# Recommendation model on Trainium2: which rows of a table are split before they are summed, and in what order the row blocks are summed

## The chip, the cores and the metric

The kernel runs on all 8 cores of one Trainium2 chip. Each core takes 256 of the 2048 samples and does the whole model for them, and the cores don't speak with each other. The metric is the device time of the slowest core in microseconds (us). TensorE (PE) multiplies matrices, VectorE (DVE) and ScalarE (ACT) work elementwise, GpSimd (POOL) issues gathers, and SyncE (SP) issues the other transfers.

## The reference

There are 26 embedding tables of 12500 rows with 64 float32 numbers each. For each sample and table 50 rows, given by index, are summed. The 26 sums and the output of a small two-layer network on the dense features stand side by side and go through two more layers.

```
pooled   = vmap(lambda tbl, idx: take(tbl, idx, axis=0).sum(axis=1))(emb_tables, sparse_features)
features = concatenate([dense_x, pooled.transpose(1, 0, 2).reshape(B, -1)], axis=1)
y        = relu(relu(features @ w1.T + b1) @ w2.T + b2)
```

## The kernel before, in words

**Counting in place of gathering.** For 24 of the tables nothing is gathered. A table lies in SBUF as 128 partitions of 98 rows each (`raw`). For each sample the kernel makes a matrix of counts, 128 x 98, that says how often each row is asked for, and the sum of the rows is then a product of counts and table: for each of the 98 rows of a partition one product of 128x64 table numbers by 128x256 counts, all into one accumulator `acc`. The other two tables are gathered on POOL, and VectorE adds what lands (`bag_part`, line 639).

**Steps.** The samples are worked in pairs, 8 pairs to a chunk, so a table has 16 chunks, and the kernel runs in steps of one chunk. In the text `k` is the step's number in its table, 0 to 15. In step k:

- TensorE counts chunk k of table t+1 (`count_chunk`, line 386: 8 products of one-hot matrices into one of two PSUM slots). It waits there for the slot to be emptied, which ScalarE did two steps earlier (lines 382 and 383), and in every fourth step for VectorE's one-hots (line 381).
- TensorE then sums one block of 7 rows of table t (`sum_rows`, lines 391 to 414). There are 14 blocks, summed in steps 1 to 14; n is the place of a block in that order. Steps 15 and 0 have no block.
- In steps 1 and 2 TensorE also multiplies the finished sums of table t-1 by the next layer's weights (`add_hidden`, line 453).
- ScalarE takes the slot of the chunk out of PSUM into `counts` (`take_counts`, line 554), and so frees it.

**Two forms of a row.** Most rows are split into two parts in the short form fp32r, a rounded one that ScalarE makes (`round_piece`, line 524, into `planes`) and the rest that VectorE subtracts (`take_rest`, line 624). The two lie side by side as 128 columns, and a row is then one product with 128 columns of weights (line 408). Rows that are not split are used as they are, in full float32, with 64 columns of weights (line 412); the even rows go to one half of `acc` and the odd ones to the other. Each such row stands in the trace as two matmuls, so a block of 7 rows has 14.

**Pieces.** A table comes in four pieces by transfer: before, three pieces of 4 blocks each, which are split, and one of 2 blocks (14 rows), the last, which is summed raw. `planes` holds two split pieces.

**The order around the change** is written out by hand. ScalarE rounds a piece before the take of the step that stands 4 before the piece's first block is due (`piece_due`, ACT_LEAD = 4): before, ahead of the takes of k = 13, 1 and 5. VectorE works in rounds of 4 steps: low one-hots, high one-hots (line 598), the weighting of half of them (line 617), and after rounds 0, 1 and 2 of each table the rest of a piece. It may be up to two rounds ahead of TensorE. SP issues the pieces' loads in the order of the pieces; a split piece waits until the same piece of the table before is split (line 295), the raw piece until the table before is summed (line 293). Each engine works strictly in the written order.

**The end.** After the last count TensorE sums the last table with nothing between the blocks, and the last layers follow.

Of the kernel before, what the change touches and what calls it, by code (L numbers as in the profile page):

```python
# [19 lines left out]
F32R = mybir.dt.float32r  # L20
# [12 lines left out]
NS = NT - GATHERED  # L33


LOW = -(-NV // P)
# [6 lines left out]
ROW_BLOCK = 7  # L43
ROW_BLOCKS = LOW // ROW_BLOCK
# [1 line left out]

PIECE = 4 * ROW_BLOCK
PIECES = -(-LOW // PIECE)  # L50
SPLITS = PIECES - 1

PAIRS = NB // 2
HALF = 64
# [9 lines left out]
CHUNKS = PAIRS // CP  # L64
# [10 lines left out]
LATE = 1  # L75
# [5 lines left out]
FIRST_HIDDEN = DENSE_LAST + 8  # L81
DENSE_PIECE = PIECES - 2

# [16 lines left out]

def place(k):

    return (k + ROW_BLOCKS) % CHUNKS


def rows_of(m):

    first = m % PIECES * PIECE
    return first, min(PIECE, LOW - first)


def split_piece(s):

    return PIECES * (s // SPLITS) + s % SPLITS


def blocks_through(m):

    first, rows = rows_of(m)
    return ROW_BLOCKS * (m // PIECES) + (first + rows) // ROW_BLOCK  # L120


def piece_due(m):

    return CHUNKS * (m // PIECES + 1) + LATE + rows_of(m)[0] // ROW_BLOCK


def unit_step(g):
# [21 lines left out]
def build():  # L150
# [20 lines left out]
    with ExitStack() as ctx:  # L171
        def sb(name, shape, dt):
            return ctx.enter_context(nc.sbuf_tensor(name, shape, dt))

        def sem(name):
            return ctx.enter_context(nc.semaphore(name))

        raw = sb("raw", [P, LOW, D], F32)
        planes = sb("planes", [P, RING, PIECE, PLANES, D], F32)
        counts = sb("counts", [P, CHUNKS, ROW_BLOCK, CHUNKS, CC], F32)  # L180
# [39 lines left out]
        rows_summed = sem("rows_summed")  # L220
# [23 lines left out]

        x_t = w1[:, :, :].rearrange("p a o -> p (a o)").rearrange("p (b n) -> p b n", b=4)
        late_rows = raw[:, rows_of(DENSE_PIECE)[0]:, :].rearrange("p l d -> p (l d)")
        dw1 = [late_rows[:, b * DI:(b + 1) * DI] for b in range(4)]
        dw2 = late_rows[:, 4 * DI:4 * DI + 4 * D].rearrange("p (b o) -> p b o", b=4)
# [11 lines left out]
        def stored(t, k):  # L260

            if t % 2 == 0:
                return counts[:, 0:ROW_BLOCKS, :, place(k), :]
            return counts[:, place(k), :, 0:ROW_BLOCKS, :].rearrange("p r a n -> p a r n")

        def counted_row(t, a, r):

            return counts[:, a, r, :, :] if t % 2 == 0 else counts[:, :, r, a, :]

        def feature_rows(f):  # L270

            return PLANES * D if f[0] == "counted" else D
# [9 lines left out]
        @block.sync  # L282
        def _(sp):
            def load_idx(i):
                if i >= 1:
                    sp.wait_ge(digits_set, 2 * IDX_TABLES * i)
                sp.dma_start(idx[0:IDX_ROWS, :, :], pair_idx[i]).then_inc(idx_loaded, 16)

            def load_piece(m):
                first, rows = rows_of(m)  # L290
                t, q = divmod(m, PIECES)
                if t >= 1 and q == SPLITS:
                    sp.wait_ge(rows_summed, ROW_BLOCKS * t)
                elif t >= 1:
                    sp.wait_ge(piece_split, SPLITS * (t - 1) + q + 1)
                elif q >= DENSE_PIECE:
                    sp.wait_ge(dense_product, 5)
                sp.dma_start(raw[:, first:first + rows, :],
                             tables[m // PIECES].rearrange("(p l) d -> p l d", l=LOW)[:, first:first + rows, :]) \
                  .then_inc(piece_loaded[q], 16)  # L300

            def load_weights(n):
                if n >= W_RING:
                    sp.wait_ge(hidden_added, n - W_RING + 1)
                else:
                    sp.wait_ge(dense_product, 4)
                kind, i = order[n]
                rows = feature_rows(order[n])
                src = ow1_counted[i] if kind == "counted" else ow1_gathered[D * (i // UNITS):D * (i // UNITS + 1), :]
                sp.dma_start(w1[0:rows, n % W_RING, :], src).then_inc(w_loaded[n % W_RING], 16)  # L310

            load_idx(0)
            sp.wait_ge(dense_loaded, 16 * 5)
            weights = 0
            for m in range(PIECES_ALL):
                t, q = divmod(m, PIECES)
                while weights < len(order) and t >= 1 and \
                        (weights < W_RING or features[order[weights - W_RING]] + 2 < piece_due(m - PIECES)):
                    load_weights(weights)
                    weights += 1  # L320
                load_piece(m)
                if q == 0 and t % IDX_TABLES == 0 and t // IDX_TABLES + 1 < IDX_LOADS:
                    load_idx(t // IDX_TABLES + 1)
                if m == DENSE_PIECE:
                    sp.dma_start(w_ends[0:D + 1, :], ow1_first).then_inc(first_w_loaded, 16)
                    sp.dma_start(ob2[:, :], ob2_in).then_inc(last_w_loaded, 16)
                if (t, q) == (2, 0):
                    sp.wait_ge(first_hidden_added, 1)
                    sp.dma_start(w_ends[:, :], ow2_in).then_inc(last_w_loaded, 16)
            for n in range(weights, len(order)):  # L330
                load_weights(n)
            sp.wait_ge(final_step, 2 * UNITS + 1)
            sp.dma_start(out.rearrange("(k p) a -> k (p a)", p=P), y_rows[:, :]).then_inc(y_stored, 16)
            sp.wait_ge(y_stored, 16)
# [41 lines left out]
        def _(pe):  # L376
# [11 lines left out]
                                     hot_low[0:K1, r % HOTS, pair // 2, :, pair % 2], start=True, stop=True)  # L388
                last.then_inc(slot_filled, 1)

            def sum_rows(t, a):


                if a == 0 and t == NS - 1:
                    pe.wait_ge(slot_emptied, CHUNKS * (t + 1))
                if a == 0 and t >= 1:
                    pe.wait_ge(sums_copied, t)
                q, first = divmod(a * ROW_BLOCK, PIECE)
                m = PIECES * t + q
                split = SPLITS * t + q  # L400
                if first == 0 and q < SPLITS:
                    pe.wait_ge(piece_split, split + 1)
                elif first == 0:
                    pe.wait_ge(piece_loaded[q], 16 * (t + 1))
                for r in range(ROW_BLOCK):
                    row = a * ROW_BLOCK + r
                    if q < SPLITS:
                        mm = pe.matmul(acc[:, 0:NB], planes[:, split % RING, first + r, :, :].rearrange("p s d -> p (s d)").bitcast(F32R),  # L408
                                       counted_row(t, a, r).bitcast(F32R), start=(row == 0), stop=False)
                    else:  # L410
                        half = row % 2
                        mm = pe.matmul(acc[half * D:(half + 1) * D, 0:NB], raw[:, row, :], counted_row(t, a, r),  # L412
                                       start=False, stop=(row >= LOW - 2))
                mm.then_inc(rows_summed, 1)

            def dense_product_of(o, b):
# [57 lines left out]
            for step in range(STEPS):  # L474
# [9 lines left out]
                t, a = divmod(step - LATE, CHUNKS)  # L484
# [12 lines left out]
        def _(act):  # L497
# [19 lines left out]
            def round_piece(n):  # L517

                m = split_piece(n)
                first, rows = rows_of(m)  # L520
                act.wait_ge(piece_loaded[m % PIECES], 16 * (m // PIECES + 1))
                if n >= RING:
                    act.wait_ge(rows_summed, blocks_through(split_piece(n - RING)))
                act.activation(planes[:, n % RING, 0:rows, 0, :].bitcast(F32R), raw[:, first:first + rows, :], ACT.Copy) \  # L524
                    .then_inc(piece_rounded, 1)
# [19 lines left out]
            def take_counts(step):  # L545

                t, k = divmod(step, CHUNKS)
                assert place(k) >= ROW_BLOCKS or LATE + place(k) < k  # L550
                act.wait_ge(slot_filled, step + 1)
                src = slots[:, step % SLOTS, :].bitcast(U8).rearrange("p (i l s) -> p l i s", i=CP, s=4)[:, 0:LOW, :, 0:2] \
                    .rearrange("p (a r) i s -> p a r i s", r=ROW_BLOCK)
                act.activation(stored(t, k).bitcast(F32R).rearrange("p a r (i s) -> p a r i s", s=2), src, ACT.Copy) \  # L554
                    .then_inc(slot_emptied, 1)
# [169 lines left out]
```

## Time and profile before

| | |
|---|---|
| median of 3 runs | 696.46 us (696.41 to 703.16) |
| the profiled execution's own time | 696.69 us |
| its span, slowest core (the 8 cores: 692.5 to 695.1 us) | 695.1 us |
| ACT, busy | 653.8 us |
| DVE, busy | 647.1 us |
| PE, busy (matmuls) | 602.6 us |
| PE weight loads (they overlap the matmuls) | 483.8 us |
| POOL, busy | 436.4 us |
| granted TensorE clock, mean of core 3 | 0.992 |
| read from HBM | 94.04 MB, 135 GB/s |

Busy time is the sum of the stretches in which an engine has an instruction in work. Times in rows are from the start of the span of core 3. A matmul's own duration is longer than the distance to the next, since they are pipelined; for TensorE the distances between starts are therefore what is read.

### The profile page before, as it was taken

To read this page: it belongs to the slowest core of one execution; us is meant where nothing else is said; L and a number is where in the kernel's file an instruction comes from. 1 tells how busy PE (TensorE), PEld (TensorE's weight loads), DVE (VectorE), ACT (ScalarE), POOL (GpSimd) and SP (SyncE) were. 2 spreads that over 40 slices of the span, in tenths; PEclk is the share of its full clock that TensorE was granted. 3 is DMA by queue.
4 is the path that set the end of the run, shared out by engine and by line. 5 is a ranking of instruction groups with operands and counts; after the bars stand their busy time and mean duration, and the time that the engine had idled before them with its cause. 6 is when DMAs were issued, how large, how long until landed. Compare 5 with 4: busy or idle time off the path is not lost.

```text
span 695.1 us, 15131 instructions; the slowest of 8 cores (692.5 to 695.1 us)
## 1 busy us (share of the span) xinstructions
PE 602.6 (87%) x5950; PEld 483.8 (70%) x5950; DVE 647.1 (93%) x450; ACT 653.8 (94%) x491; POOL 436.4 (63%) x213
## 2 busy tenths in 40 slices
PE   1888998889898889998988989999888899998986
PEld 1667767768677667676676776776766777766764
DVE  8899999999999999999999999999999999999922
ACT  3899999999999999999999999999999999999960
POOL 7888888888888888888888888588700000000000
PEclk9989999999999999999999999999999999999999
DMA  6272743544444346345445454364344334541600
GB/s 167 77 236 76 231 114 115 167 143 151 143 148 159 95 143 202 97 159 162 147 142 161 120 162 146 95 196 132 121 155 134 115 116 127 183 136 67 200 28 1
DMA packets 27735, 95.03 MB, mean 137 GB/s; under 512 B 6231, under 2 KB 8129, under 8 KB 27666
## 3 DMA queue, kind: packets, MB, share of 16 engines
q1 hardware_dynamic: 19410, 85.69, 38.2%
q0 software_dynamic: 6448, 6.67, 4.4%
q10 hardware_dynamic: 1808, 1.71, 0.9%
q8 instruction: 49, 0.80, 0.5%
q14 instruction: 20, 0.16, 0.1%
HBM read 94.04 MB, written 0.00 MB: 135 GB/s over the span
## 4 chain that ended last, share of the span: by engine, by line
DVE 47%; issue 22%; PE 18%; ACT 11%; DVEq 1%; DMA 1%; ACTq 0%
DVE hot_high L598 21%; DVE hot_low L598 11%; DVE planes L624 10%; ACT counts L554 8%; PE acc L408 7%; PE slots L386 5%; PE acc L412 3%; ACT planes L524 3%; DVE hot_low L617 2%; DVE bag_part L639 2%; PE hidden L453 2%; DVE high L582 1%; DVE low L588 1%; PE hidden L423 1%; DMA idx<-pair_idx 1%
## 5 line engine op out<-in xcount | busy, mean ns | idle before, releaser
L554 ACT ACTIVATE counts<-slots 128x1568 fp32r<-128x1568 uint8 x384 | 544.2, 1538 | 14.5 <-PE slots L386 13.2
L369 POOL DMA_INDIRECT rows_in<-tables,bag_idx_sb x200 | 427.2, 2136 | 61.8 <-issue 53.4
L408 PE MATMUL acc<-counts,planes 128*128 128x256 f32 x2016 | 314.0, 296 | 2.9 <-ACT feat_t L535 2.2
L386 PE MATMUL slots<-hot_low,hot_high 115*128 115x98 bf16 x3072 | 209.3, 210 | 83.6 <-ACT counts L554 60.4
L386 PEld LDWEIGHTS slots<-hot_low,hot_high 115*128 115x128 bf16 x3072 | 160.4, 99 | 170.0 <-issue 150.3
L408 PEld LDWEIGHTS acc<-counts,planes 128*128 128x128 f32 x2016 | 261.0, 191 | 5.2 <-issue 5.2
L598 DVE TENSOR_TENSOR hot_high<-iota,high 114x4096 bf16<-114x4096 uint16 x96 | 219.4, 2285 | 0.0
L598 DVE TENSOR_TENSOR hot_low<-iota,low 114x3136 bf16<-114x3136 uint16 x96 | 171.6, 1787 | 6.6 <-PE slots L386 5.2
L624 DVE TENSOR_TENSOR planes<-raw,planes 128x1792 fp32r<-128x1792 f32 x72 | 145.8, 2026 | 17.8 <-ACT planes L524 15.7
L524 ACT ACTIVATE planes<-raw 128x1792 fp32r<-128x1792 f32 x72 | 125.6, 1745 | 6.8 <-PE acc L408 6.8
L617 DVE TENSOR_SCALAR hot_low<-hot_low 50x3136 bf16<-50x3136 bf16 x96 | 93.7, 976 | 10.2
L412 PE MATMUL acc<-counts,raw 128*64 128x256 f32 x672 | 92.5, 386 | 0.0
L412 PEld LDWEIGHTS acc<-counts,raw 128*64 128x64 f32 x672 | 50.1, 136 | 25.1
L453 PE MATMUL hidden<-w,feat_t 128*128 128x512 f32 (+1 forms) x104 | 54.4, 606 | 0.7 <-ACT feat_t L535 0.7
L535 ACT ACTIVATE feat_t<-acc 128x256 f32<-128x256 f32 x24 | 9.4, 393 | 9.2 <-PE acc L412 9.2
L453 PEld LDWEIGHTS hidden<-w,feat_t 128*128 128x128 f32 (+1 forms) x104 | 16.5, 193 | 2.2 <-issue 1.6
L639 DVE TENSOR_TENSOR bag_part<-bag_part,rows_in 128x320 f32<-128x320 f32 x32 | 15.5, 484 | 0.0
L423 PE MATMUL hidden<-w,raw 128*128 128x256 f32 x32 | 10.8, 468 | 0.0
L675 DVE SCALAR_TENSOR_TENSOR hot_high<-hidden,w_ends 128x512 f32<-128x512 f32 x2 | 1.4, 686 | 8.8 <-PE hidden L453 8.8
L423 PEld LDWEIGHTS hidden<-w,raw 128*128 128x128 f32 x32 | 6.7, 233 | 0.7
L582 DVE TENSOR_SCALAR high<-idx 114x128 uint16<-114x128 int32 x24 | 6.7, 281 | 0.3 <-DMA idx<-pair_idx 0.3
L588 DVE SCALAR_TENSOR_TENSOR low<-high,idx 114x128 uint16<-114x128 uint16 x24 | 6.8, 285 | 0.1
(32 smaller groups left out, 36.6 us busy)
## 6 DMA issues: line engine op xcount, KB each, us to landing
raw<-tables SPq DMA_DIRECT2D x72, 896.0 KB, 6.6
raw<-tables SPq DMA_DIRECT2D x24, 448.0 KB, 5.5
w<-ow_counted SPq DMA_DIRECT2D x24, 256.0 KB, 3.6
rows_in<-tables,bag_idx_sb POOLq DMA_INDIRECT x200, 4.9
idx<-pair_idx SPq DMA_DIRECT2D x12, 114.0 KB
raw<-dw_t ACTq DMA_DIRECT2D x1, 1024.0 KB, 8.3
w<-dense_t ACTq DMA_DIRECT2D x1, 512.0 KB, 4.8
w<-ow_gathered SPq DMA_DIRECT2D x4, 128.0 KB, 3.7
```

Of the source, the lines that this page charges most:

```text
L369: pool.indirect_dma_start(rows_in[:, m % GROUP_RING, j * D:(j + 1) * D], None, all_rows, bass.IndirectOffsetOnAxis(ap=bag_idx[:, n:n + 1], ...
L386: last = pe.matmul(slots[:, step % SLOTS, i * STRIDE:i * STRIDE + LOW], hot_high[0:K1, r % HOTS, pair // 2, :, pair % 2], hot_low[0:K1, r ...
L408: mm = pe.matmul(acc[:, 0:NB], planes[:, split % RING, first + r, :, :].rearrange("p s d -> p (s d)").bitcast(F32R), counted_row(t, a, r). ...
L412: mm = pe.matmul(acc[half * D:(half + 1) * D, 0:NB], raw[:, row, :], counted_row(t, a, r), start=False, stop=(row >= LOW - 2))
L423: mm = pe.matmul(hidden[o % 2][:, 0:NB], dw1[b][:, o * P:(o + 1) * P], x_t[:, b, :], start=(b == 0), stop=(b == 3))
L453: mm = pe.matmul(hidden[k][:, :], feat_t[0:rows, n % W_RING, cols], w1[0:rows, n % W_RING, :], start=False, stop=(n == len(order) - 1))
L524: act.activation(planes[:, n % RING, 0:rows, 0, :].bitcast(F32R), raw[:, first:first + rows, :], ACT.Copy) \
L554: act.activation(stored(t, k).bitcast(F32R).rearrange("p a r (i s) -> p a r i s", s=2), src, ACT.Copy) \
L598: return dve.tensor_tensor(dst, a, b, ALU.is_equal)
L617: dve.tensor_scalar(second, second, SECOND, None, ALU.mult).then_inc(weighted_second, 1)
L624: dve.tensor_tensor(planes[:, n % RING, 0:rows, 1, :].bitcast(F32R), raw[:, first:first + rows, :], planes[:, n % RING, 0:rows, 0, :], ALU ...
L639: dve.tensor_tensor(bag_part[:, :], before, rows_in[:, m % GROUP_RING, :], ALU.add).then_inc(group_added, 1)
```

## The change

28 of the 98 rows are summed raw instead of 14. The pieces are now 4, 4 and 2 blocks that are split (70 rows) and one of 4 blocks that is raw. The raw blocks are not the last in the order of the sums but stand between the split ones: 0, 1, **10**, 2, 3, **11**, 4, 5, **12**, 6, 7, **13**, 8, 9. So raw blocks fall in steps k = 3, 6, 9 and 12. The due places of the split pieces move with it, from n = 0, 4, 8 to n = 0, 6, 12, and so do the places where ScalarE rounds (ahead of the takes of k = 13, 3 and 9) and where VectorE takes the rest (after rounds 0, 1 and 3). The raw piece of the next table is loaded once the last raw block (n = 11) is summed.

```
-PIECE = 4 * ROW_BLOCK
-PIECES = -(-LOW // PIECE)
+PIECE_BLOCKS = (range(0, 4), range(4, 8), range(8, 10), range(10, 14))
+PIECE = ROW_BLOCK * max(len(b) for b in PIECE_BLOCKS)
+PIECES = len(PIECE_BLOCKS)
 SPLITS = PIECES - 1
+BLOCK_ORDER = (0, 1, 10, 2, 3, 11, 4, 5, 12, 6, 7, 13, 8, 9)
...
 def place(k):
-    return (k + ROW_BLOCKS) % CHUNKS
+    return ROW_BLOCKS + k if k < CHUNKS - ROW_BLOCKS else BLOCK_ORDER[k - (CHUNKS - ROW_BLOCKS)]

 def rows_of(m):
-    first = m % PIECES * PIECE
-    return first, min(PIECE, LOW - first)
+    blocks = PIECE_BLOCKS[m % PIECES]
+    return ROW_BLOCK * blocks[0], ROW_BLOCK * len(blocks)

 def blocks_through(m):
-    first, rows = rows_of(m)
-    return ROW_BLOCKS * (m // PIECES) + (first + rows) // ROW_BLOCK
+    return ROW_BLOCKS * (m // PIECES) + BLOCK_ORDER.index(PIECE_BLOCKS[m % PIECES][-1]) + 1

 def piece_due(m):
-    return CHUNKS * (m // PIECES + 1) + LATE + rows_of(m)[0] // ROW_BLOCK
+    return CHUNKS * (m // PIECES + 1) + LATE + BLOCK_ORDER.index(PIECE_BLOCKS[m % PIECES][0])
...
                 if t >= 1 and q == SPLITS:
-                    sp.wait_ge(rows_summed, ROW_BLOCKS * t)
+                    sp.wait_ge(rows_summed, blocks_through(m - PIECES))
...
-            def sum_rows(t, a):
+            def sum_rows(t, n):
...
-                q, first = divmod(a * ROW_BLOCK, PIECE)
-                m = PIECES * t + q
+                a = BLOCK_ORDER[n]
+                q = [a in blocks for blocks in PIECE_BLOCKS].index(True)
+                first = a * ROW_BLOCK - rows_of(q)[0]
```

## Rows read from the trace of the kernel before

**Rows 1.** The page, part 1: busy time, share of the span, instructions, by engine.
```profile
PE 602.6 (87%) x5950; PEld 483.8 (70%) x5950; DVE 647.1 (93%) x450; ACT 653.8 (94%) x491; POOL 436.4 (63%) x213
```

**Rows 2.** Busy by stretch: length, PE, PEld, DVE, ACT, POOL, clock, DMA share, GB/s.
```profile
95.00:230.00 135.00, 120.61 (x1215) 97.38 (x1216) 131.68 (x93) 133.77 (x101) 119.91 (x56) 1.00 0.47 146
...
588.00:669.00 81.00, 71.48 (x724) 57.68 (x724) 72.29 (x46) 81.00 (x61) 0.00 (x0) 1.00 0.41 131
```

**Rows 3.** Waits, 500 to 665 us: who waited for whom, total, times, longest.
```profile
ACT counts L554 <- PE slots L386: 1.0, 4, 0.4
```

**Rows 4.** Timeline of ACT over one table: start, length, line, how many.
```profile
615.74 1.58 ACT L554 ACTIVATE counts<-slots 128x1568 fp32r<-128x1568 uint8 x1
617.10 1.80 ACT L524 ACTIVATE planes<-raw 128x1792 fp32r<-128x1792 f32 x1
618.69 5.69 ACT L554 ACTIVATE counts<-slots 128x1568 fp32r<-128x1568 uint8 x4
...
625.71 11.20 ACT L554 ACTIVATE counts<-slots 128x1568 fp32r<-128x1568 uint8 x8
...
642.40 0.47 ACT L535 ACTIVATE feat_t<-acc 128x256 f32<-128x256 f32 x1
642.67 1.58 ACT L554 ACTIVATE counts<-slots 128x1568 fp32r<-128x1568 uint8 x1
```

**Rows 5.** Timeline of PE over the same table, steps 1, 2, 7, 13, 14.
```profile
615.82 0.54 PE L386 MATMUL slots<-hot_low,hot_high 115*128 115x98 bf16 x8 [0.84 <-ACT counts L554]
...
618.00 0.54 PE L386 MATMUL slots<-hot_low,hot_high 115*128 115x98 bf16 x8
...
627.47 0.53 PE L386 MATMUL slots<-hot_low,hot_high 115*128 115x98 bf16 x8 [1.50 <-ACT counts L554]
...
635.69 0.54 PE L386 MATMUL slots<-hot_low,hot_high 115*128 115x98 bf16 x8
636.15 1.94 PE L412 MATMUL acc<-counts,raw 128*64 128x256 f32 x14
638.03 0.55 PE L386 MATMUL slots<-hot_low,hot_high 115*128 115x98 bf16 x8
```

**Rows 6.** Timeline of DVE in the same table, rounds 1 and 2.
```profile
619.22 2.03 DVE L624 TENSOR_TENSOR planes<-raw,planes 128x1792 fp32r<-128x1792 f32 x1
...
625.59 0.97 DVE L617 TENSOR_SCALAR hot_low<-hot_low 50x3136 bf16<-50x3136 bf16 x1
```

**Rows 7.** Timeline of all engines, 140 to 144 us: steps 12 and 13.
```profile
140.78 0.97 DVE L617 TENSOR_SCALAR hot_low<-hot_low 50x3136 bf16<-50x3136 bf16 x1
...
142.16 0.54 PE L386 MATMUL slots<-hot_low,hot_high 115*128 115x98 bf16 x8 [0.70 <-DVE hot_low L617]
...
142.80 1.48 ACT L554 ACTIVATE counts<-slots 128x1568 fp32r<-128x1568 uint8 x1 [0.19 <-PE slots L386]
143.45 0.56 PE L386 MATMUL slots<-hot_low,hot_high 115*128 115x98 bf16 x8
```

**Rows 8.** Timeline of all engines, first table: a rounding and the rest behind it.
```profile
50.27 1.70 ACT L524 ACTIVATE planes<-raw 128x1792 fp32r<-128x1792 f32 x1 [1.06 <-PE acc L408]
...
52.07 2.03 DVE L624 TENSOR_TENSOR planes<-raw,planes 128x1792 fp32r<-128x1792 f32 x1 [0.43 <-ACT planes L524]
```

**Rows 9.** Groups of the page: shape, count, busy, mean ns, idle before.
```profile
L624 DVE TENSOR_TENSOR planes<-raw,planes 128x1792 fp32r<-128x1792 f32 x72 | 145.8, 2026 | 17.8 <-ACT planes L524 15.7
L524 ACT ACTIVATE planes<-raw 128x1792 fp32r<-128x1792 f32 x72 | 125.6, 1745 | 6.8 <-PE acc L408 6.8
```

**Rows 10.** Line 535 alone: ns min/median/max, first and last start.
```profile
L535 ACT ACTIVATE feat_t<-acc x24: 376/378/472, 68.4 to 688.0; 128x256 f32<-128x256 f32 x24
```

**Rows 11.** Timeline of PE: gathered sums being turned, which happens in four tables.
```profile
571.19 1.31 PE L438 MATMUL turned<-ident,bag_part 128*64 128x128 f32 x10
```

**Rows 12.** Timeline of PE in the end: four split blocks of the last table.
```profile
681.07 3.63 PE L408 MATMUL acc<-counts,planes 128*128 128x256 f32 x28 [0.67 <-DVE planes L624]
```

**Rows 13.** Line 298 alone, the 96 loads of pieces, from issue to landing.
```profile
DMA to landing us min/median/max: 3.3/6.0/10.6
```

More of the change, by code:

```diff
@@ L389, in count_chunk @@
                 last.then_inc(slot_filled, 1)
-            def sum_rows(t, a):
-                if a == 0 and t == NS - 1:
+            def sum_rows(t, n):
+                if n == 0 and t == NS - 1:
                     pe.wait_ge(slot_emptied, CHUNKS * (t + 1))
-                if a == 0 and t >= 1:
+                if n == 0 and t >= 1:
                     pe.wait_ge(sums_copied, t)
-                q, first = divmod(a * ROW_BLOCK, PIECE)
-                m = PIECES * t + q
+                a = BLOCK_ORDER[n]
+                q = [a in blocks for blocks in PIECE_BLOCKS].index(True)
+                first = a * ROW_BLOCK - rows_of(q)[0]
                 split = SPLITS * t + q
@@ L408, in sum_rows @@
                         mm = pe.matmul(acc[:, 0:NB], planes[:, split % RING, first + r, :, :].rearrange("p s d -> p (s d)").bitcast(F32R),
-                                       counted_row(t, a, r).bitcast(F32R), start=(row == 0), stop=False)
+                                       counted_row(t, a, r).bitcast(F32R), start=(n == 0 and r == 0),
+                                       stop=(n == ROW_BLOCKS - 1 and r == ROW_BLOCK - 1))
                     else:
@@ L412, in sum_rows @@
                         mm = pe.matmul(acc[half * D:(half + 1) * D, 0:NB], raw[:, row, :], counted_row(t, a, r),
-                                       start=False, stop=(row >= LOW - 2))
+                                       start=False, stop=False)
                 mm.then_inc(rows_summed, 1)
@@ L549, in take_counts @@
                 t, k = divmod(step, CHUNKS)
-                assert place(k) >= ROW_BLOCKS or LATE + place(k) < k
+                assert place(k) >= ROW_BLOCKS or LATE + BLOCK_ORDER.index(place(k)) < k
                 act.wait_ge(slot_filled, step + 1)
```

## The prediction

> **What bounds the kernel now.** I read the busy shares first. ACT 94%, DVE 93%, PE 87% [rows 1]: no engine stands out, and the two that the change relieves are the fullest. The stretches say it more sharply. In the late one, after the gathers, ACT is busy 81.00 of 81.00 us and DVE 72.29; in the early one DVE is busy 131.68 and ACT 133.77 of 135 [rows 2]. Then the waits: over 165 us ACT stood 1.0 us for PE [rows 3]. So ACT sets the pace, with DVE as close to it while DVE also adds gathered rows. What matters is why ACT doesn't wait for PE, for the change makes PE slower.
>
> The timelines of one table answer that. Call C(k) the start of PE's count in step k and T(k) the start of ACT's take. Five distances rule the coupling:
> - A take follows a take by (11.20 - 1.58) / 7 = 1.37 us; a rounding between two takes adds 7.02 - 4 x 1.37 = 1.54 [rows 4].
> - T(k) is at least C(k) + 0.64 (142.16 to 142.80) [rows 7].
> - C(k) is at least T(k-2) + 1.76 (625.71 to 627.47), the slot's emptying [rows 4, 5].
> - A PE step with a split block, where nothing holds it, is 1.29 (142.16 to 143.45) [rows 7]; with the hidden product 2.18 (615.82 to 618.00); with a raw block 2.34 (635.69 to 638.03) [rows 5].
> - C of a step whose one-hots are new is 1.38 behind the start of their weighting (140.78 to 142.16) [rows 7].
>
> Two slots let PE be ahead by little: 2 x 1.37 - 1.76 - 0.64 = 0.34 us. A raw step is 2.34 - 1.37 = 0.97 longer than a take. So a raw step starves ACT by some 0.6 unless ACT has something else to do just then. Before, it has: the two raw steps 13 and 14 stand behind the rounding ahead of take 13, and the double-length steps 1 and 2 behind the rounding ahead of take 1. That placing is the cover.
>
> **The parts of the change.** *ACT's own work.* One rounding of three is halved. From 1745 ns for 1792 columns [rows 9] and 378 for 256 [rows 10], a column costs 0.89 ns, so 896 fewer save 0.80 us in each table. *DVE's own work.* Half of 2.03 us is the bound [rows 9], about 0.95 a table. If both were all, each table would be that much shorter.
>
> *PE.* Two more raw blocks are 2 x (2.34 - 1.29) = 2.1 us a table. PE has that room on average: 81.00 - 71.48 in three tables is 3.2 a table [rows 2]. It doesn't have it where it is needed. Take T(0) = 0 and go through the table with raw steps 3, 6, 9, 12 and roundings ahead of takes 3, 9, 13:
> - C(1) = 0.08 as now (615.74 to 615.82) [rows 4, 5], C(2) = 2.26, so T(2) = 2.90, against 2.74 by ACT alone. The rounding that covered step 1 is gone from there; late by 0.16.
> - T(3) = 2.90 + 1.37 + 1.54 = 5.81; C(3) = 4.44, C(4) = 6.78, T(4) = 7.42: late by 0.24.
> - C(5) = 8.07, C(6) = 9.36, T(6) = 10.16. Step 6 is raw: C(7) = 11.70, T(7) = 12.34 against 11.53: late by 0.81. Nothing on ACT stands between takes 3 and 9, so two raw steps share one cover.
> - C(8) = 12.99 by PE alone. Then the rounding ahead of take 9 covers step 9, and the half one ahead of take 13 covers step 12.
>
> From T(8) on ACT leads. T(8) to the next T(0) is now 642.67 - (625.71 + 3 x 1.37) = 12.85 [rows 4]; with the full rounding ahead of take 9 added and the half one in place of the full one, 12.85 + 1.54 - 0.80 = 13.59. With T(8) = 13.71 by PE and ACT the table would be 27.3.
>
> *DVE, the moved wait.* DVE works in order, and the rest of the second piece stands behind its rounding, which is now ahead of take 3 instead of take 1. That rounding starts 1.36 after T(2), lasts 1.80 [rows 4], and the rest starts 0.10 after its end (51.97 to 52.07) [rows 8]: 2.90 + 1.36 + 1.80 + 0.10 = 6.16. DVE would be there by about 5, since its own work in a table falls to some 26, so it stands about 1 us. Behind the rest are the one-hots of steps 8 to 11: the weighting starts 6.37 after the rest (619.22 to 625.59) [rows 6] and C(8) is 1.38 behind that, so C(8) = 13.91, T(8) = 14.55, and the next T(0) = 28.1. PE waits at step 8 for DVE, which waited for ACT's rounding, which waited for PE's step 2.
>
> The period is thus between 27.3 (DVE's part not felt) and 28.1. I take 27.8: all the distances of the longer chain are measured, but some are of the slow kind (the roundings average 1.745, not 1.80 [rows 9], in both forms of table). Before it is 26.93 late (615.74 to 642.67) [rows 4], and (642.4 - 68.4) / 21 = 27.33 on the average of the first 21 intervals [rows 4, 10].
>
> *The four turned sums.* They add 1.31 us of PE [rows 11] to step 6, now a raw one: C(7) = 13.01, C(8) = 14.30, T(8) = 14.94, 0.6 later than otherwise, and their copy and product in steps 8 and 10 about 0.3. Before, a rounding ahead of take 5 covered them. 4 x 0.9 = 3.6.
>
> *The end.* Two blocks change from 3.63 / 4 = 0.91 [rows 12] to at most 638.03 - 636.15 = 1.88 [rows 5]: +1.9, less the 0.67 wait for DVE, since the third piece is now due last [rows 12]: +1.2. Bounds: 0 and 1.9. The first table starts with waits of its own (1.06 for PE ahead of a rounding [rows 8]) and is put at no change.
>
> *SP and the loads.* The raw piece has twice the bytes and waits for n = 11 (end of step 12, about 22.5 on the scale above); it is needed in step 3 of the next table, 27.8 + 4.9 = 32.7. That leaves 10.2 us, where loads land in 6.0, at most 10.6 [rows 13]. Its place ahead of the next piece in SP's queue holds that one back by nothing, which waits for DVE until after 26. POOL's queue is not passed.
>
> **The sum** is made on the profiled execution, 696.69 us, 0.2 above the median. The 22 intervals between the first and last-but-one copies were 574.0 + 26.9 = 600.9. They become 22 x 27.8 + 3.6 = 615.2: +14.3. With the end, +15.5: 712.2, and some rounding up for the longer constants, **713 us** by the median. With 28.1, the turns and 1.9 it is 720.
>
> **Rivals.**
> *The DVE wait isn't felt* (0.2). DVE gets the rest sooner, or PE's latency at step 8 is shorter. For it: in rows 7 the 1.38 is one instance. Then 27.3 x 22 + 3.6 + 1.2 - 600.9 = +4.5: 701, within 1%.
> *PE's room is enough after all* (0.12), the other side. If ACT were starved nowhere, the table would be 26.93 - 0.80 = 26.1 late and, with DVE at 27.33 - 0.95 = 26.4, early; 22 x 26.3 = 578.6, 22 less, +1.2: about 676. It decides at a lead of more than 0.97 where I read 0.34. Against it is step 7 now: PE idles 1.50 for the slot [rows 5], so it can't run ahead when it has time. For it: PE's weight loads are at 70% [rows 1].
> The Trainium skill, Perfetto Trace Analysis, Identifying the Most-Contended Engine, judges TensorE's headroom by MFU and the share of weight loads and not by matmul busy time. By that rule a third of TensorE is free, the relieved engines set the time, and the sum would be the rival's 676; the 1.50 us of idle for a slot says that the room can't be used where it lies.
> *The raw piece lands late* (0.06), slower still. At 10.6 and a need after 10.2, with a lap of other loads, 0.5 a table: 22 x 0.5 = 11 on top, 724.
> *The change doesn't do what it says*, if a half rounding cost as much as a whole; 0.8 a table more, over 720. The 378 ns for 256 columns [rows 10] speak against it (0.02).
> The forecast has 0.6.
>
> **Numbers.** About 1% (7 us) is what can be told from no change. Slower by more: 0.6 + 0.06 + 0.02 = 0.68. Within: 0.2, the second case. Faster: 0.12. Range 700 to 720: the forecast with its bounds 27.3 to 28.1, and the second case; left out are 676 and 724.
>
> **What would show it.** In the profile after: L524 in two forms, the half one near 950 ns; ACT waiting for PE in each table, above all ahead of take 7 (0.8) and take 8; DVE's rest waiting for the rounding about 1 us a table; PE waiting for the weighting at step 8; period 27.8. Wrong it would be if PE waited for ACT as long as now and ACT stood nowhere, or if L412's step were not 2.34 when alone between split blocks.

## The result, and the profile after

The changed kernel takes **738.71 us** (median; 733.71 to 744.6) against 696.48: a ratio of 1.0585 with an interval of 1.0483 to 1.0686. It is slower, by 42 us; 16 were forecast. Its profiled execution is the shortest of its runs, 733.71 us, with a span of 731.9 on core 2. The cores lie between 726.4 and 731.9. All ratios leave out runs in which a die was slowed at a lower clock, or that lie over 1.5% above the fastest of their kernel: of the experiments below these are one run of hid and all runs of lead6, which therefore has no ratio.

The page of the kernel after (busy time, share, instructions by engine; a group with shape, count, busy, mean ns, idle before):

```profile
PE 655.2 (90%) x6286; PEld 502.7 (69%) x6286; DVE 625.0 (85%) x450; ACT 643.7 (88%) x491; POOL 363.3 (50%) x213
...
L559 ACT ACTIVATE counts<-slots 128x1568 fp32r<-128x1568 uint8 x384 | 549.0, 1491 | 57.8 <-PE slots L389 51.4
```

Its groups with shapes kept apart, the halved piece alone:

```profile
L529 ACT ACTIVATE planes<-raw 128x896 fp32r<-128x896 f32 x24 | 22.6, 942 | 8.9 <-PE acc L412 8.9
...
L629 DVE TENSOR_TENSOR planes<-raw,planes 128x896 fp32r<-128x896 f32 x24 | 26.2, 1093 | 8.6 <-ACT planes L529 7.8
```

Against [rows 1] ACT is busy 10 us less and DVE 22, and both stand idle instead. The half rounding takes 942 ns, the half rest 1093. ACT's roundings cover 21 us less (81.8 + 22.6 against the 125.6 of [rows 9]). Its busy time falls by only 10, since neighbouring instructions overlap (a take lasts 1.49 us and the next starts 1.37 behind it), and fewer of them are neighbours now. Ahead of its takes ACT now stood 51.4 us for PE.

The first copy of `acc` starts at 68.4 before and at 69.2 after, the last but one 600.9 and 633.2 us later. So 32.3 of the 36.8 us of the span lie in those 22 intervals; 0.8 lie ahead of them and 3.7 behind. I read the intervals one by one, from copy to copy. The kernel after has **two lengths of table**: 27.9 us (seven of them), and 29.1 to 29.5 (ten, and the last one with 28.9). The four tables with a turned sum are apart, 29.0 on this core.

**A table of 27.9.** The timelines of ACT, DVE and PE from 386.64, where this table's T(0) is (start, length, engine, line):

```profile
390.85 1.69 ACT L529 ACTIVATE planes<-raw 128x1792 fp32r<-128x1792 f32 x1
...
392.63 2.02 DVE L629 TENSOR_TENSOR planes<-raw,planes 128x1792 fp32r<-128x1792 f32 x1 [1.51 <-issue]
...
398.21 0.55 PE L389 MATMUL slots<-hot_low,hot_high 115*128 115x98 bf16 x8
...
398.86 1.48 ACT L559 ACTIVATE counts<-slots 128x1568 fp32r<-128x1568 uint8 x1 [0.70 <-PE slots L389]
399.01 0.97 DVE L622 TENSOR_SCALAR hot_low<-hot_low 50x3136 bf16<-50x3136 bf16 x1
...
400.24 0.54 PE L389 MATMUL slots<-hot_low,hot_high 115*128 115x98 bf16 x8 [0.58 <-DVE hot_low L622]
...
400.88 1.48 ACT L559 ACTIVATE counts<-slots 128x1568 fp32r<-128x1568 uint8 x1 [0.54 <-PE slots L389]
```

This is the forecast's table, row by row. C(7) is 11.57 (11.70 forecast) and take 7 is late by 0.70 (0.81). The rest starts 0.09 behind the rounding's end (392.54 to 392.63) after 1.51 of standing (the profile names no releaser here; in 16 of the 27 waits of this kind it names the rounding), its weighting starts 6.38 later, and PE waits for it in step 8: T(8) is 14.24 (14.55). The next T(0) is at 414.54: 27.90.

**A table of 29.1 to 29.5.** The timeline of PE over two boundaries of the kernel after, one where nothing special follows (steps 15, 0, 1 and 2) and one that turns slow (steps 15, 0, 1 and 2; the last line is ACT's take of step 2):

```profile
383.95 0.54 PE L389 MATMUL slots<-hot_low,hot_high 115*128 115x98 bf16 x8 [0.24 <-ACT counts L559]
385.31 0.53 PE L389 MATMUL slots<-hot_low,hot_high 115*128 115x98 bf16 x8 [0.82 <-ACT counts L559]
386.68 0.54 PE L389 MATMUL slots<-hot_low,hot_high 115*128 115x98 bf16 x8 [0.84 <-ACT counts L559]
387.06 1.08 PE L412 MATMUL acc<-counts,planes 128*128 128x256 f32 x7
387.98 1.02 PE L458 MATMUL hidden<-w,feat_t 128*128 128x512 f32 x2
388.84 0.54 PE L389 MATMUL slots<-hot_low,hot_high 115*128 115x98 bf16 x8
```

```profile
326.59 0.53 PE L389 MATMUL slots<-hot_low,hot_high 115*128 115x98 bf16 x8 [0.18 <-ACT counts L559]
327.96 0.54 PE L389 MATMUL slots<-hot_low,hot_high 115*128 115x98 bf16 x8 [0.84 <-ACT counts L559]
329.33 0.54 PE L389 MATMUL slots<-hot_low,hot_high 115*128 115x98 bf16 x8 [0.83 <-ACT counts L559]
329.71 1.49 PE L412 MATMUL acc<-counts,planes 128*128 128x256 f32 x7
331.00 1.91 PE L458 MATMUL hidden<-w,feat_t 128*128 128x512 f32 x2
332.70 0.86 PE L389 MATMUL slots<-hot_low,hot_high 115*128 115x98 bf16 x8
...
333.66 1.48 ACT L559 ACTIVATE counts<-slots 128x1568 fp32r<-128x1568 uint8 x1 [1.46 <-PE slots L389]
```

The same seven and two matmuls that take 1.08 and 1.02 in the first take 1.49 and 1.91, the eight of the count 0.86 in place of 0.54. Step 1 lasts 3.37 (329.33 to 332.70) and not 2.16 (386.68 to 388.84), and take 2 stands 1.46 for PE: that is the longer table. The busy time by stretch says why (length, PE, PEld, DVE, ACT, POOL, granted clock, DMA share, GB/s):

```profile
325.00:328.00 3.00, 1.99 (x25) 1.68 (x25) 2.97 (x3) 3.00 (x4) 0.00 (x0) 1.00 0.81 275
328.00:330.50 2.50, 1.67 (x21) 1.54 (x22) 2.50 (x3) 2.50 (x3) 1.48 (x1) 0.92 0.43 126
330.50:333.50 3.00, 3.00 (x15) 1.78 (x14) 2.62 (x2) 1.70 (x2) 2.55 (x2) 0.50 0.63 248
```

The granted clock is 1.00, then in part and then wholly 0.50: TensorE's clock fell from 2.4 to 1.2 GHz. Ahead of the fall PE was busy only 1.99 of 3.00 and 1.67 of 2.50 us. It counts, waits 0.84 for ACT to empty a slot, counts, waits again. The waits at the first boundary, behind which the clock stayed at 1.00, are as long; what decides at which boundary it falls, the runs don't show. That the clock follows how busy TensorE has lately been is also the Trainium skill's rule (TensorE: Matmul & The Clock Gate, The HAM clock gate); this trace agrees, with 0.50 behind those stretches.

Before the change the clock was 1.00 over whole stretches of tables [rows 2]. This is PE at a boundary of the kernel before, steps 15, 0 and 1:

```profile
640.38 0.55 PE L386 MATMUL slots<-hot_low,hot_high 115*128 115x98 bf16 x8
641.37 0.54 PE L386 MATMUL slots<-hot_low,hot_high 115*128 115x98 bf16 x8 [0.44 <-ACT counts L554]
642.74 0.53 PE L386 MATMUL slots<-hot_low,hot_high 115*128 115x98 bf16 x8 [0.83 <-ACT counts L554]
```

Steps 13 and 14 were raw, so PE was busy up to step 15 and waited only ahead of steps 0 and 1, where now waits stand ahead of steps 15, 0 and 1. Between the first and the last-but-one copy the clock fell 11 times on core 2 of the kernel after, and 8 to 11 times on every core; before the change it fell on none of seven cores and once on the eighth. On core 2 a fall costs about 1.35 us: 15 us in all. Where the falls are differs from core to core, and the slowest core counts. The 11 us by which the runs differ are not the clock's alone, though: in the run of 744.6 us the slowest core spans 742.9 at a mean clock of 0.968, and in the profiled one a core with the same 0.968 spans 730.0. What that core lost is open.

### The profile page after: what moved, and what is told of

It reads as the page before. It is cut to its first block, busy times and chain, and to the rows that moved or that the text cites. A ratio compares the mean times of both kernels' runs of the same rounds, so it can differ in the third digit from the quotient of the medians.

```text
span 731.9 us, 15803 instructions; the slowest of 8 cores (726.4 to 731.9 us)
## 1 busy us (share of the span) xinstructions
PE 655.2 (90%) x6286; PEld 502.7 (69%) x6286; DVE 625.0 (85%) x450; ACT 643.7 (88%) x491; POOL 363.3 (50%) x213
## 4 chain that ended last, share of the span: by engine, by line
PE 32%; ACT 24%; issue 22%; DVE 19%; DMA 2%; DVEq 0%; ACTq 0%; SPq 0%
ACT counts L559 20%; PE acc L412 10%; DVE hot_high L603 9%; PE slots L389 8%; PE acc L417 8%; PE hidden L458 5%; DVE hot_low L603 4%; ACT planes L529 4%; DVE hot_low L622 2%; DMA raw<-tables 1%; DVE planes L629 1%; DVE bag_part L644 1%; DVE high L587 1%; DMA idx<-pair_idx 0%; PE turned L443 0%
## 5 line engine op out<-in xcount | busy, mean ns | idle before, releaser
L559 ACT ACTIVATE counts<-slots 128x1568 fp32r<-128x1568 uint8 x384 | 549.0, 1491 | 57.8 <-PE slots L389 51.4
L372 POOL DMA_INDIRECT rows_in<-tables,bag_idx_sb x200 | 353.6, 1768 | 148.0 <-DVE bag_part L644 90.9
L389 PE MATMUL slots<-hot_low,hot_high 115*128 115x98 bf16 x3072 | 214.4, 213 | 67.5 <-ACT counts L559 46.7
L412 PE MATMUL acc<-counts,planes 128*128 128x256 f32 x1680 | 269.0, 302 | 2.6 <-ACT feat_t L540 2.6
L412 PEld LDWEIGHTS acc<-counts,planes 128*128 128x128 f32 x1680 | 223.7, 196 | 5.8 <-issue 5.8
L629 DVE TENSOR_TENSOR planes<-raw,planes 128x1792 fp32r<-128x1792 f32 (+1 forms) x72 | 123.5, 1715 | 75.0 <-ACT planes L529 49.4
L417 PE MATMUL acc<-counts,raw 128*64 128x256 f32 x1344 | 186.3, 386 | 0.5 <-DMA raw<-tables 0.5
L417 PEld LDWEIGHTS acc<-counts,raw 128*64 128x64 f32 x1344 | 100.6, 136 | 52.0 <-issue 1.8
L529 ACT ACTIVATE planes<-raw 128x1792 fp32r<-128x1792 f32 (+1 forms) x72 | 104.4, 1450 | 8.9 <-PE acc L412 8.9
L458 PE MATMUL hidden<-w,feat_t 128*128 128x512 f32 (+1 forms) x104 | 63.8, 701 | 0.7 <-ACT feat_t L540 0.7
```

Source lines behind the costliest of these rows:

```text
L372: pool.indirect_dma_start(rows_in[:, m % GROUP_RING, j * D:(j + 1) * D], None, all_rows, bass.IndirectOffsetOnAxis(ap=bag_idx[:, n:n + 1], ...
L389: last = pe.matmul(slots[:, step % SLOTS, i * STRIDE:i * STRIDE + LOW], hot_high[0:K1, r % HOTS, pair // 2, :, pair % 2], hot_low[0:K1, r ...
L458: mm = pe.matmul(hidden[k][:, :], feat_t[0:rows, n % W_RING, cols], w1[0:rows, n % W_RING, :], start=False, stop=(n == len(order) - 1))
L629: dve.tensor_tensor(planes[:, n % RING, 0:rows, 1, :].bitcast(F32R), raw[:, first:first + rows, :], planes[:, n % RING, 0:rows, 0, :], ALU ...
```

## The experiments

All are edits of the changed kernel; "before" is the kernel before on the same chip, 696.8 to 696.9. Where the last block of the order is a raw one, its last two rows close the sum, as before the change.

**fill.** Work for PE at the boundary of the tables.

```
+            pe.wait_ge(ident_ready, 1)
...
+                if CHUNKS < step < COUNTED_STEPS and step % CHUNKS in (CHUNKS - 1, 0):
+                    for _ in range(3):
+                        pe.matmul(turned[:, 2 * P:3 * P], ident[:, :], ident[:, :], start=True, stop=True)
```

> The changed kernel, with three idle-time products (identity by identity, into an unused part of a PSUM bank) behind the counts of steps 15 and 0 of each table, some 0.4 to 0.8 us of extra TensorE work a table where it otherwise stands for the slot; the output is untouched. Theory A (the clock): a table costs 27.9 us while TensorE's clock is granted in full, and 29.0 to 29.5 where it is halved just behind the three short steps 15, 0 and 1. With those steps filled the clock holds, all tables become 27.9 and the time falls from 738 to 712 to 718, with a mean granted clock of 0.99. Theory B (starvation alone: raw steps cost more between split blocks, and the clock is a symptom): extra work only makes it slower, 738 to 745.

717.53 us, ratio 1.0292 (1.0275 to 1.0309), clocks 0.993 to 0.998. PE's timeline of it, steps 15 to 2:

```profile
349.15 0.54 PE L389 MATMUL slots<-hot_low,hot_high 115*128 115x98 bf16 x8 [0.31 <-ACT counts L563]
349.53 0.89 PE L485 MATMUL turned<-ident 128*128 128x128 f32 x6
350.52 0.53 PE L389 MATMUL slots<-hot_low,hot_high 115*128 115x98 bf16 x8
350.89 0.90 PE L485 MATMUL turned<-ident 128*128 128x128 f32 x6
351.89 0.53 PE L389 MATMUL slots<-hot_low,hot_high 115*128 115x98 bf16 x8
...
354.05 0.53 PE L389 MATMUL slots<-hot_low,hot_high 115*128 115x98 bf16 x8
```

The waits are filled, step 1 takes 2.16, and the intervals are 27.9 to 28.1 (29.0 to 29.1 in the four with a turned sum, 27.6 in the last). Between the first and the last-but-one copy the clock fell on none of the 8 cores. More work on TensorE made the kernel 21 us faster, and its tables are as long as those of the kernel after in which the clock held. Starvation alone is refuted: it explains the 27.9, and the clock explains the longer tables.

**block28.** The four raw blocks together at the end.

```
-BLOCK_ORDER = (0, 1, 10, 2, 3, 11, 4, 5, 12, 6, 7, 13, 8, 9)
+BLOCK_ORDER = tuple(range(14))
```

> 28 raw rows as in the change, but the four raw blocks stand together at the end of the order (n = 10 to 13), so the roundings are ahead of takes 13, 1 and 5. By the five distances of the prediction step 14 ends late, so TensorE has no idle step 15 and 0: two takes late by about 0.6 and 0.4 and one by 1.0 at the end, period 28.0, hardly other than the change's 27.9. Theory A: only one short idle is left at the boundary, the clock holds and the time is 713 to 720. Theory B (spreading makes raw blocks dear): the block form has the same amount of raw work without the spreading, and would come near 697 to 705.

720.64 us, 1.0361 (1.0315 to 1.0406), just over the 713 to 720 of theory A. Intervals 28.06, with a turned sum 29.3; no fall of the clock between those copies on any core. PE's timeline of steps 15, 0 and 1:

```profile
351.70 0.92 PE L389 MATMUL slots<-hot_low,hot_high 115*128 115x98 bf16 x16
353.96 0.53 PE L389 MATMUL slots<-hot_low,hot_high 115*128 115x98 bf16 x8 [1.34 <-ACT counts L559]
```

The block form is 3 us slower than the spread form with its clock held (fill), and 18 faster than the spread form as it is. So in the tables the amount of raw work costs about as much in a row as spread (28.06 against 27.9), and it is the spreading that lost the clock: four raw blocks in a row keep PE at work through steps 15 and 0, and one wait is left, of 1.34, behind which the clock holds.

**spread14.** The 14 raw rows of before, spread.

```
-PIECE_BLOCKS = (range(0, 4), range(4, 8), range(8, 10), range(10, 14))
+PIECE_BLOCKS = (range(0, 4), range(4, 8), range(8, 12), range(12, 14))
-BLOCK_ORDER = (0, 1, 10, 2, 3, 11, 4, 5, 12, 6, 7, 13, 8, 9)
+BLOCK_ORDER = (0, 1, 2, 3, 12, 4, 5, 6, 7, 13, 8, 9, 10, 11)
```

> 14 raw rows as before the change, but the two raw blocks stand at n = 4 and n = 9 instead of at the end; roundings ahead of takes 13, 2 and 7. TensorE's and ScalarE's total work is that of the kernel before. By the five distances each raw step has no rounding behind it and starves ScalarE by 0.6: period 28.0 to 28.1 against 27.3, so 711 to 715 while the clock holds, and with the clock halved in part of the tables (steps 15 and 0 are then idle as in the change) up to 735. If the amount of raw work and not its place were what costs, it would stay at 697 to 700.

761.69 us, 1.0937 (1.0916 to 1.0957): slower than all of the expectation. All engines have the work of the kernel before. Its shortest intervals are 29.0 to 29.2, not 28.1, and most are near 30; the clock fell 18 times in the 22 intervals, on every core. The timelines of one table show what the hand calculation left out, a DVE wait:

```profile
382.53 1.49 ACT L559 ACTIVATE counts<-slots 128x1568 fp32r<-128x1568 uint8 x1 [0.39 <-PE slots L389]
...
383.91 1.68 ACT L529 ACTIVATE planes<-raw 128x1792 fp32r<-128x1792 f32 x1
...
385.70 2.02 DVE L629 TENSOR_TENSOR planes<-raw,planes 128x1792 fp32r<-128x1792 f32 x1 [1.60 <-ACT planes L529]
...
393.37 0.53 PE L389 MATMUL slots<-hot_low,hot_high 115*128 115x98 bf16 x8 [1.10 <-DVE hot_low L622]
```

The third piece's rounding comes ahead of take 7, DVE's rest stands 1.60 us for it, and the one-hots of step 12 behind that rest make PE wait 1.10. ACT stands 0.39 behind each raw step, where the prediction's lead of 0.34 had left 0.6, and 1.06 ahead of take 12. Added to the 27.3 of before, 2 x 0.39 + 1.06 gives the 29.1 of the shortest tables.

**spread14fill.** The kernel of spread14 with the filler.

```
 BLOCK_ORDER = (0, 1, 2, 3, 12, 4, 5, 6, 7, 13, 8, 9, 10, 11)
...
+                        pe.matmul(turned[:, 2 * P:3 * P], ident[:, :], ident[:, :], start=True, stop=True)
```

> The kernel with 14 raw rows spread (n = 4 and 9), with the filler products of steps 15 and 0. It took 762 us without them, at a mean clock of 0.948; its fastest tables were 29.0 to 29.1 and most about 30.2. If the clock is what separates those, all tables become 29.0 to 29.1 and the time falls to 732 to 738, still over 5% above the kernel before with the same amount of work on every engine: that rest is then the placing alone (two uncovered raw steps and VectorE's wait for the roundings). If the placing of raw blocks is harmless by itself and only the clock costs, it falls to 700 or below.

740.48 us, 1.0629 (1.0611 to 1.0647). Intervals are 29.1, and 28.7 in the last three; on core 3 two of the first five are 29.8 and 30.0, the second with the only fall of the clock on any core. With the filler 21 us of the 65 are gone, the clock's part; the placing's is 44. The profiled execution took 738.26; the median is 2 us more and as much above the expected range, and what those runs had in addition no trace shows. With the amount of work unchanged, but for the filler, the places of two raw blocks and two roundings cost 6%.

**lead6.** Roundings two steps earlier.

```
-ACT_LEAD = 4
+ACT_LEAD = 6
```

> The changed kernel with ScalarE rounding 6 steps ahead instead of 4: roundings ahead of takes 11, 1 and 7. By the five distances the takes late are 4 (0.6) and 10 (0.8 to 0.9), none at 2 and 7, and VectorE's rest no longer waits for the rounding at the one-hots of step 8: period 27.5 against 27.9, worth 9 us at a full clock. Theory A: the boundary of the tables is as idle as in the change, so the halved clock stays and the time is 725 to 732. Theory B: 27.5 is reached on all tables, 706 to 712.

780.41 us on the slowest core. Its cores 1 to 3 lost time in the first table (core 3's first copy starts at 103.9 us, core 4's at 71.8), where PE stands for nothing that the profile names, so I read cores 4 to 7, with spans of 741 to 747. The expectation fails there too: the shortest intervals are 28.3, not 27.5. ACT's and PE's timelines on core 4:

```profile
354.49 1.70 ACT L529 ACTIVATE planes<-raw 128x1792 fp32r<-128x1792 f32 x1 [0.70 <-PE acc L412]
...
357.70 0.54 PE L389 MATMUL slots<-hot_low,hot_high 115*128 115x98 bf16 x8 [1.04 <-ACT counts L559]
```

The rounding ahead of take 11 needs the half of `planes` that the second piece holds, and that piece's last block, block 7, is n = 10 in the new order, summed in step 11. ACT waits 0.70 for it and PE then waits for ACT; the expectation left this wait out. The clock fell 9 to 11 times on these cores. What held the three cores back in the beginning stays open.

**hid.** The hidden products in the idle steps.

```
-HIDDEN_STEP = 1
+HIDDEN_STEP = 15
```

> The changed kernel with the hidden products of each table in steps 15 and 0 instead of 1 and 2: real work where TensorE stands idle at the boundary, none of it added. Theory A: like the filler this keeps the clock at full, every table 27.9 and the time 712 to 718. The period stays at 27.9, not less, although steps 1 and 2 are now short, because take 2 still starts at about 2.8, the rounding follows it, and the chain rounding, VectorE's rest, one-hots, step 8 sets take 8. Rival: the filler helped in some other way than by the clock (it delayed the counts of the boundary), and then the time stays near 730, or the shorter steps 1 and 2 alone give a period under 27.3.

721.03 us over four runs, 716.90, 717.55 and 724.51 in the three that count, 1.0347 (1.0289 to 1.0405). The profiled execution spans 713.4 to 715.3, and the clock fell at most once on a core in the 22 intervals. Intervals are mostly 27.85 to 27.9, those ahead of a turned sum 28.4 (see v21hid) and those with it 28.9. So real work in steps 15 and 0 keeps the clock as the filler does. The table doesn't get shorter though steps 1 and 2 do, as the DVE chain says: PE now waits about 1.0 us a table for the weighting, where it waited 0.58.

**lead5fill.** Filler, and roundings one step earlier.

```
-ACT_LEAD = 4
+ACT_LEAD = 5
...
+                        pe.matmul(turned[:, 2 * P:3 * P], ident[:, :], ident[:, :], start=True, stop=True)
```

> The changed kernel with the filler products of steps 15 and 0 and with ScalarE rounding 5 steps ahead instead of 4: roundings ahead of takes 12, 2 and 8. VectorE's rest then finds its rounding done, and the wait of step 8 for the weighting goes. By the five distances takes are late at 4 (0.4) and 7 (0.8) only: 27.3 a table and 702 to 706. If VectorE's wait is not what sets take 8, the tables stay at 27.9 and the time at 717.

708.24 us, 1.0176 (1.0149 to 1.0203): 9 us less than fill, 2 above the expectation. Intervals are 27.2 to 27.5 with one of 27.8, and 28.9 to 29.1 with a turned sum. In the stretch from 330 to 500 us PE didn't wait once for DVE's one-hots. That is the price of the moved wait, 0.4 to 0.7 a table, as far as one edit can tell: it also moves the roundings, ACT's covers, by a step, which by the five distances leaves the sum at 27.3.

**hidlead5.** Both placings, no filler, all 28 rows raw.

```
-ACT_LEAD = 4
+ACT_LEAD = 5
-HIDDEN_STEP = 1
+HIDDEN_STEP = 15
```

> 28 raw rows in the order of the change, the hidden products in steps 15 and 0 (which holds the clock) and roundings 5 steps ahead (which takes VectorE's wait away). By the five distances: takes late at 7 (0.6) and 10 (0.5), 27.1 a table, 695 to 700: about the kernel before, so that what remains of the change's cost is gone by placing alone, with all 28 rows raw. If raw blocks between split ones had a cost of their own beyond their 1.05 us a step, it stays above 705.

**695.24 us**, 0.9969 (0.9955 to 0.9983): at or just below the kernel before. Intervals are 26.7 (27.1 expected), 27.2 ahead of a turned sum and 28.4 with it; ACT stands for PE once a table, 0.39 ahead of take 7, where 0.6 and another 0.5 ahead of take 10 were expected. The profiled execution is the longest of eleven, 701.95: its core 1 makes its first copy some 9 us later than the others, for a reason that stays open, and its intervals are like theirs. PE's timeline of steps 15, 0 and 1:

```profile
347.38 0.54 PE L389 MATMUL slots<-hot_low,hot_high 115*128 115x98 bf16 x8
347.75 1.09 PE L458 MATMUL hidden<-w,feat_t 128*128 128x512 f32 x2
348.74 0.53 PE L389 MATMUL slots<-hot_low,hot_high 115*128 115x98 bf16 x8
349.11 1.08 PE L458 MATMUL hidden<-w,feat_t 128*128 128x512 f32 x2
350.11 0.54 PE L389 MATMUL slots<-hot_low,hot_high 115*128 115x98 bf16 x8
```

Two edits of one number each took away all that the change had cost. No run has these two edits on the kernel before, so it isn't shown that raw rows are free: the kernel before might gain by them too.

**v21.** 21 raw rows, one block at n = 5 and two at the end.

```
-PIECE_BLOCKS = (range(0, 4), range(4, 8), range(8, 10), range(10, 14))
+PIECE_BLOCKS = (range(0, 4), range(4, 8), range(8, 11), range(11, 14))
-BLOCK_ORDER = (0, 1, 10, 2, 3, 11, 4, 5, 12, 6, 7, 13, 8, 9)
+BLOCK_ORDER = (0, 1, 2, 3, 4, 11, 5, 6, 7, 8, 9, 10, 12, 13)
```

> 21 raw rows, half-way: pieces of 4, 4 and 3 split blocks and 3 raw ones, of which two stay at the end of the order (n = 12, 13), behind the rounding ahead of take 13, and one stands at n = 5, in step 6, behind the rounding ahead of take 6 (1.13 us); TensorE idled 1.5 us there before. By the five distances no take is late but by 0.1, so ScalarE's saved 0.4 a table comes through: 26.5 a table late and 26.9 early, 684 to 690. The clock holds, since the boundary is as before. If any raw block away from the end costs (the reading of the spread kernel as such), it is 697 or more.

**690.74 us**, 0.9917 (0.9895 to 0.9940), the fastest kernel here, and 0.7 above the expected range. Intervals are 26.7 to 27.0 early, 26.5 late and 27.5 to 27.7 with a turned sum. ACT's and PE's timelines around its single raw block, in step 6:

```profile
348.72 0.54 PE L389 MATMUL slots<-hot_low,hot_high 115*128 115x98 bf16 x8
...
349.19 1.94 PE L417 MATMUL acc<-counts,raw 128*64 128x256 f32 x14
349.77 1.39 ACT L529 ACTIVATE planes<-raw 128x1344 fp32r<-128x1344 f32 x1
...
350.98 9.81 ACT L559 ACTIVATE counts<-slots 128x1568 fp32r<-128x1568 uint8 x7
351.06 0.55 PE L389 MATMUL slots<-hot_low,hot_high 115*128 115x98 bf16 x8
```

ACT rounds while PE does the raw block, and its seven takes follow without a gap. This raw block away from the end costs ACT nothing, since a rounding stands behind it.

**v21hid.** The kernel of v21 with the hidden products in steps 15 and 0.

```
-HIDDEN_STEP = 1
+HIDDEN_STEP = 15
```

> The kernel with 21 raw rows, and the hidden products in steps 15 and 0 instead of 1 and 2. TensorE has room there in either place; ScalarE's work is the bound in both. Theory: the same time as with the products in steps 1 and 2, within 3 us, 684 to 690. If TensorE's lead at the boundary matters for ScalarE's takes 15 and 0, it is 3 to 10 us slower.

694.12 us, 0.9966 (0.9946 to 0.9986): 3.4 us slower than v21. The theory's "within 3 us" and its range are missed; it lies where the rival had it, 3 to 10 us slower. Most intervals are as in v21 (26.7 to 27.0 early, 26.5 late). The four ahead of the turned sums are 27.7 to 27.9, and ACT's timeline there shows why:

```profile
151.08 0.38 ACT L540 ACTIVATE feat_t<-acc 128x256 f32<-128x256 f32 x1 [0.74 <-PE hidden L458]
```

The copy of `acc` waits 0.74 for the hidden product of step 0, which in v21 was done ahead of it, 14 steps earlier in the order; in hid and hidlead5 the same wait is 0.33. It comes once for each turned sum. The other part is the clock: on core 4 it fell in three intervals, 0.7, 1.2 and 1.3 us longer than in v21, where it fell in none on any core. The last table is 3 us shorter. So moving the hidden products isn't free.

## Why the prediction was wrong

**Right.** *Direction and mechanism:* slower, since ACT is starved by raw steps that no rounding covers. *The table:* 27.8 forecast, 27.9 measured wherever the clock held. Within it, take 7 (0.81 forecast, 0.70 measured) and the DVE chain to step 8, shown by its rows and by lead5fill, in which it is gone and the time 9 us less. *ACT's and DVE's savings:* 0.80 and 0.95 a table forecast; 1703 - 942 = 0.76 and 2026 - 1093 = 0.93 measured. *SP and the loads:* PE waited for a load of `raw` once, 0.5 us. *The rival "PE's room is enough"*: excluded, and with it the reading that a third of TensorE was free by the share of its weight loads. That share is 69% now, and PE still made ACT wait 51 us.

**Wrong.** The step that failed is the sum: it carried over a full clock. I took the distances between PE's starts, all of which [rows 5, 7] hold at a granted 1.00 [rows 2], and went through the table only as far as T(8), where ACT leads again. I didn't look at what PE does then. Before, the raw steps 13 and 14 kept it at work up to step 15; with them moved away it waits ahead of steps 15, 0 and 1, the clock falls to half behind such boundaries (11 of 22 on the slowest core), and each fall makes the table about 1.35 us longer. Two of the things that I looked at could have told me. The waits of PE for ACT were in the profile of before as a cushion, and moving the raw blocks meant moving where that cushion lies. And the count-only steps 15 and 0 are the only place where PE's steps are short. There was no rival for the clock, so 738.7 lay outside 700 to 720 though the likeliest table was right.

**Terms of the sum, measured.** In fill, where the clock holds, the 22 intervals are 618.4 against 615.2 forecast. A turned sum costs 1.1, not 0.9. The end is +2.4 in fill (21.1 from the last-but-one copy to the last, against 18.7) and +3.6 after, not +1.2. Of this 2.0 are the last twelve blocks (15.3 against 13.3, in both), where 1.2 was forecast: with no counts between them, two raw blocks side by side stood 1.56 apart before, and one between split blocks takes 1.87, so the old raw blocks became dearer too. The rest, 0.5 in fill and 1.6 after, is the first two blocks, which run at the low clock in part, longest after: 2.48 us for one in the rows. The first table, put at no change, is +0.8 after and +1.6 in fill. What is left in the intervals of the profiled execution, 32.3 - 17.5 = 15 us, is the clock. Between the medians of the two kernels are 738.7 - 717.5 = 21; the other 6 us are not accounted for by any trace.

```profile
705.64 2.48 PE L412 MATMUL acc<-counts,planes 128*128 128x256 f32 x7
...
713.33 0.95 ACT L529 ACTIVATE planes<-raw 128x896 fp32r<-128x896 f32 x1 [8.91 <-PE acc L412]
```

These are the last table's second block and its third piece's rounding, in the timelines of the kernel after: a slow start, and the rounding waits for PE, so that the third piece is ready long before it is due.

## What to carry to other kernels

In engines that are coupled by two buffers, an average of idle time is no room: go through one period start by start, note which long step has other work standing behind it on the starved engine, and move the cover with the step or leave both. When work is taken away from one place of TensorE's timeline, look at how long the stretch of short steps and waits there becomes, as the clock may fall behind it and the price is paid by whatever comes next; real work that can stand elsewhere, such as the hidden products here, can fill that stretch, if nothing then waits for it there (the 0.74 us of v21hid). A kernel whose time differs by some per cent between runs and cores, with a granted clock that differs too, may have such a place.

## What the runs showed of the hardware

TensorE's clock fell to one half with no wait of PE at that place longer than 0.84 us. What PE did before it fell was three counts of 0.54 us with waits of 0.2 to 0.84 ahead of them, and it fell in 11 of 22 tables on one core, behind waits as long as at the boundaries where it held; with 0.9 us of filler in each of two steps it fell in none. The length of one wait doesn't tell: the clock held behind one of 1.50 [rows 5] and one of 1.34 (block28). A fall cost 1.2 to 1.6 us of a table, more than each of the waits ahead of it. And with counts between the blocks, a block of raw rows cost the same, 2.33 to 2.36 us a step, alone between split blocks as next to another one; without counts, in the end, it was 1.87 alone and 1.56 next to another.
